# Cross-attention projections in 64-row tiles, one whole job to a group, with the maxima spread round them

### What does this kernel compute?

```python
B, S, SK, D, H, DK = 4, 512, 1024, 256, 16, 16
x = x + cross_attention(layernorm(x), ctx, ctx, mask)   # this block holds the change
x = x + ffn_block(layernorm(x))                         # causal attention over B, router, 8 experts

def cross_attention(q, k, v, mask):
    query, key, value = (split_heads(t @ w.T) for t, w in ((q, w_q), (k, w_k), (v, w_v)))
    query, key = rope(query), rope(key)
    scores = einsum("bhqd,bhkd->bhqk", query, key) / sqrt(DK)
    scores = where(mask == 0, -10000.0, scores)
    return einsum("bhqk,bhkd->bhqd", softmax(scores), value).merge_heads() @ w_o.T
```

### What was edited?

Each pair of 256-column projection jobs becomes one whole job of 512 columns, in two steps. The first, `part`, comes after the third score of a group, and the second after the fourth. In each step both 64-row halves of the array do six matmuls of 256 columns, one half into each bank of a `wide` buffer; in the second step the halves exchange banks, which adds the other half of the contraction. The 56 jobs inside the groups become 28. They leave the narrow ring, and take a wide buffer from `part` until they are emptied, in one instruction of 512 columns instead of two of 256. PLAN has half as many entries. Maxima are dealt out with weight 3 to a group with a projection and 7 to one without (usually one, and two to three). The first maximum goes ahead of the group's second score only where a group has more than one.

```diff
-PLAN = [(18, (26, 27, 28, 30), (), (3, 12), (9, 10, 11, 14, 16, 17, 18, 19), ()),
-        (None, (), (4, 5, 6, 7, 9, 10, 11, 12), (7, 16), (18, 19, 20, 22, 23, 24, 25, 27), (13, 14, 15, 16)),
-        (-6, (3, 4, 6, 7), (13, 14, 15, 16, 17, 18, 19, 20), (), (), (8, 10, 11, 12)),
-        (None, (), (), (), (), (8, 10, 11, 12))]
+PLAN = [(18, (26, 28), (), (3, 12), (9, 11, 16, 18), ()),
+        (None, (), (4, 6, 9, 11), (7, 16), (18, 20, 23, 25), (13, 15)),
+        (-6, (3, 6), (13, 15, 17, 19), (), (), (8, 11)),
+        (None, (), (), (), (), (8, 11))]
...
-        timed += [(first + (last - first) * n / (len(todo) - 2), j) for n, j in enumerate(todo[:-2])] + [(last - 0.01, todo[-2]), (last + 0.1, todo[-1])]
+        shares = [3 if g in full else 7 for g in range(first, last)]
+        upto = [sum(shares[:n + 1]) * (len(todo) - 2) / sum(shares) for n in range(len(shares))]
+        timed += [(first + next(i for i, c in enumerate(upto) if c > n + 0.45) + n / 100, j) for n, j in enumerate(todo[:-2])] + [(last - 0.01, todo[-2]), (last + 0.1, todo[-1])]
...
-        steps = [("score", 4 * g)] + [("job", j) for j in tops[:1]] + [("score", 4 * g + 1)] + [("weigh", g - 1)] * (g > 0)
-        steps += [("score", 4 * g + 2)] + [("job", j) for j in tops[1:2]] + [("score", 4 * g + 3)]
-        return steps + [("job", j) for j in tops[2:] + rest]
+        fore, tops = (tops[:1], tops[1:]) if len(tops) > 1 else ([], tops)
+        steps = [("score", 4 * g)] + [("job", j) for j in fore] + [("score", 4 * g + 1)] + [("weigh", g - 1)] * (g > 0)
+        steps += [("score", 4 * g + 2)] + [("job", j) for j in starts + tops[:1]] + [("score", 4 * g + 3)]
+        return steps + [("job", j) for j in tops[1:] + ends + rest]
...
     def in_ring(j):
-        return j[0] in ("q", "k", "v", "mxt", "score", "oP") or j[0] == "out" and j[1] < QUADS - 1
+        return j[0] in ("q", "k", "v", "mxt", "score", "oP") and not by_row_halves(j) or j[0] == "out" and j[1] < QUADS - 1
...
+            if j[0] in ("q", "k", "v", "oP"):
+                newest = wide_slot[j] = wide_slot["part", *j]
+                wide_before[j] = None
+                continue
+            n = 1 - newest if held is None else 1 - held
+            newest = wide_slot[j] = n
...
+        def product_by_row_halves(slot, swap, left, right):
+
+            passes = [(a, c, k) for a, c in ((0, 0), (0, 1), (1, 0)) for k in range(KC)]
+            for n, (a, c, k) in enumerate(passes):
+                for i in range(2):
+                    bank, rows = i ^ swap, slice(HALF * i, HALF * i + HALF)
+                    last = nc.tensor.matmul(slot[:, bank, 0:D], left(bank)(a, k)[rows], right(bank)(c, k)[rows],
+                                            start=(swap, n) == (0, 0), stop=(swap, n) == (1, len(passes) - 1))
+            return last
```

More of the change, by code:

```diff
@@ L69, in attention_order @@
         if b == 0:
-            timed += [(n + 2.2, ("q", 1, n // 2, n % 2)) for n in range(4)] + [(5.5, ("rope", 1, 2))]
+            timed += [(2 * n + 2.2, ("q", 1, n)) for n in range(2)] + [(5.5, ("rope", 1, 2))]
         if x is not None:
@@ L73, in attention_order @@
             timed += [(g + x + n, ("xn", r, n)) for n in range(QT)] + [(g + x + 6.2, ("xT", r))]
-            timed += [(g + at + 0.2, ("q", r, n // 2, n % 2)) for n, at in enumerate(q)] + [(g + q[-1] + 0.5, ("rope", r, 2))]
-        timed += [(g + at + 0.2, ("v", t, n // 4, n // 2 % 2, n % 2)) for n, at in enumerate(v)]
+            timed += [(g + at + 0.2, ("q", r, n)) for n, at in enumerate(q)] + [(g + q[-1] + 0.5, ("rope", r, 2))]
+        timed += [(g + at + 0.2, ("v", t, n // 2, n % 2)) for n, at in enumerate(v)]
         if k:
             timed += [(g + at + 0.5, ("c", t + 1, n)) for n, at in enumerate(c)]
-            timed += [(g + at + 0.2, ("k", t + 1, n // 4, n // 2 % 2, n % 2)) for n, at in enumerate(k)] + [(g + k[4 * n + 3] + 0.5, ("rope", t + 1, n)) for n in range(2)]
+            timed += [(g + at + 0.2, ("k", t + 1, n // 2, n % 2)) for n, at in enumerate(k)] + [(g + k[2 * n + 1] + 0.5, ("rope", t + 1, n)) for n in range(2)]
         if b > 0:
-            timed += [(g + 2.2, ("oT", b - 1))] + [(g + at + 0.2, ("oP", b - 1, n // 2, n % 2)) for n, at in enumerate(o)]
+            timed += [(g + 2.2, ("oT", b - 1))] + [(g + at + 0.2, ("oP", b - 1, n)) for n, at in enumerate(o)]
     for quad in range(QUADS - 1):
@@ L83, in attention_order @@
     timed += [(GROUPS - 12.8, ("oT0", B - 1)), (GROUPS - 9.5, ("oP0", B - 1))]
+    full = {int(t) for t, j in timed if j[0] in ("q", "k", "v", "oP")}
     for quad in range(1, QUADS):
@@ L86, in attention_order @@
         todo = maxes(quad)[AHEAD if quad == 1 else 0:]
-        timed += [(first + (last - first) * n / (len(todo) - 2), j) for n, j in enumerate(todo[:-2])] + [(last - 0.01, todo[-2]), (last + 0.1, todo[-1])]
+        shares = [3 if g in full else 7 for g in range(first, last)]
+        upto = [sum(shares[:n + 1]) * (len(todo) - 2) / sum(shares) for n in range(len(shares))]
+        timed += [(first + next(i for i, c in enumerate(upto) if c > n + 0.45) + n / 100, j) for n, j in enumerate(todo[:-2])] + [(last - 0.01, todo[-2]), (last + 0.1, todo[-1])]
+    whole = [(t, j) for t, j in timed if j[0] in ("q", "k", "v", "oP")]
+    timed = [(t, j) for t, j in timed if j[0] not in ("q", "k", "v", "oP")]
+    for t, j in whole:
+        timed += [(t, ("part", *j)), (t + 0.1, j)]
     timed.sort(key=lambda x: x[0])
@@ L94, in steps_of @@
         tops, rest = [[j for j in here if (j[0] == "max") == is_max] for is_max in (True, False)]
+        starts, ends = [j for j in rest if j[0] == "part"], [j for j in rest if j[0] in ("q", "k", "v", "oP")]
+        rest = [j for j in rest if j not in starts + ends]
         if g >= late:
             return [("job", ("pair", g)), ("score", 4 * g + 2), ("score", 4 * g + 3), ("weigh", g - 1)] + [("job", j) for j in rest]
-        steps = [("score", 4 * g)] + [("job", j) for j in tops[:1]] + [("score", 4 * g + 1)] + [("weigh", g - 1)] * (g > 0)
-        steps += [("score", 4 * g + 2)] + [("job", j) for j in tops[1:2]] + [("score", 4 * g + 3)]
-        return steps + [("job", j) for j in tops[2:] + rest]
+        fore, tops = (tops[:1], tops[1:]) if len(tops) > 1 else ([], tops)
+        steps = [("score", 4 * g)] + [("job", j) for j in fore] + [("score", 4 * g + 1)] + [("weigh", g - 1)] * (g > 0)
+        steps += [("score", 4 * g + 2)] + [("job", j) for j in starts + tops[:1]] + [("score", 4 * g + 3)]
+        return steps + [("job", j) for j in tops[1:] + ends + rest]
     steps = [steps_of(g) for g in range(GROUPS)]
@@ L191, in cross_attention, with by_row_halves @@
     BY_DVE = {("rope", 0, 2), ("rope", 0, 0)}
+    in_groups = {j for now in group_steps for what, j in now if what == "job"}
+    def by_row_halves(j):
+        return j[0] in ("q", "k", "v", "oP") and j in in_groups
     def turned_by_dve(j):
@@ L196, in on_pe @@
     def on_pe(j):
-        return j[0] in ("xT", "q", "k", "v", "max", "mxt", "out", "oT", "oT0", "oT1", "oP", "oP0", "oP1", "warm")
+        return j[0] in ("xT", "part", "q", "k", "v", "max", "mxt", "out", "oT", "oT0", "oT1", "oP", "oP0", "oP1", "warm")
     def on_act(j):
@@ L230, in cross_attention @@
     ring_no = {j: n for n, j in enumerate(ring)}
-    wide_slot, wide_before, held = {}, {}, None
+    wide_slot, wide_before, held, newest = {}, {}, None, 1
     for j in order:
@@ L236, in cross_attention @@
                 continue
-            n = len(wide_slot) % 2 if held is None else 1 - held
-            wide_slot[j] = n
+            if j[0] in ("q", "k", "v", "oP"):
[4 more added lines that the diff above has]
+            newest = wide_slot[j] = n
             wide_before[j] = next((i for i in reversed(list(wide_slot)[:-1]) if wide_slot[i] == n), None)
@@ L622, in job @@
                     act.wait_ge(*sets_stored(set_before(block_of)))
-                dst, src = turn_a[set_of(b, part)][:, eo, cols], slot[:, cols]
+                dst, src = turn_a[set_of(b, part)][:, eo, cols], slot[:, cols] if not by_row_halves(j) else slot[:, :, 0:D]
+                if by_row_halves(j):
+                    dst = dst.rearrange("p (i n) -> p i n", i=2)
             elif kind == "v":
@@ L630, in job @@
                 kts = range(4 * g + 2 * n, 4 * g + 2 * n + 2)[slice(j[4], j[4] + 1) if j[4:] else slice(0, 2)]
-                dst, src = vaug[b % 2][:, kts.start:kts.stop, :, 0:DK], slot[:, columns(j[4:])].rearrange("p (k h d) -> p k h d", k=len(kts), h=H)
+                dst = vaug[b % 2][:, kts.start:kts.stop, :, 0:DK]
+                if by_row_halves(j):
+                    src = slot[:, :, 0:D].rearrange("p k (h d) -> p k h d", h=H)
+                else:
+                    src = slot[:, columns(j[4:])].rearrange("p (k h d) -> p k h d", k=len(kts), h=H)
             else:
@@ L805, in _ @@
             elif kind == "oP":
-                b, n, i = j[1:]
-                xb = xt[:, QT * b + 2 * n + i, :]
```

(27 more changed lines are left out.)

### What does the profiler show before the change?

The page is one execution under the profiler, slowest core; times in us unless marked ns, Lnnn a source line. Parts: engine busy times, 40 slices in busy tenths (PEclk is TensorE's granted clock), DMA queues, the critical chain, the costliest instruction groups (busy, mean ns, idle before and its releaser), DMA issues. The chain is left out here.

```text
span 779.9 us, 13563 instructions
## 1 busy us (share of the span) xinstructions
PE 698.6 (90%) x4426; PEld 432.9 (56%) x4426; DVE 556.5 (71%) x919; ACT 494.3 (63%) x984; POOL 355.0 (46%) x262
## 2 busy tenths in 40 slices
PE   2278999999999999999999999889785789999996
PEld 2265444444444434444333343767664779999995
DVE  4998787888778788878988953579971425555553
ACT  2032587887777787777776778556561056767673
POOL 4947754955020590569399500000255413544444
PEclk9779799999999999999999999999996699999999
DMA  9675278488575652388788500499247156633321
GB/s 263 213 251 166 113 255 264 129 266 295 192 221 144 193 193 82 116 256 272 238 281 274 193 3 1 120 391 314 48 119 267 55 110 141 109 37 35 39 28 21
DMA packets 59719, 130.73 MB, mean 168 GB/s; under 512 B 8868, under 2 KB 26308, under 8 KB 58196
## 3 DMA queue, kind: packets, MB, share of 16 engines
q1 hardware_dynamic: 33364, 72.86, 28.2%
q0 software_dynamic: 16848, 35.95, 18.2%
q10 hardware_dynamic: 9440, 21.06, 9.1%
HBM read 80.80 MB, written 69.39 MB: 193 GB/s over the span
## 5 line engine op out<-in xcount | busy, mean ns | idle before, releaser
L781 DVE TENSOR_REDUCE mx<-wide 128x2 f32<-128x1024 f32 x256 | 307.3, 1223 | 58.5 <-PE wide L935 57.0
L643 ACT ACTIVATE probs<-narrow 128x512 f32<-128x512 f32 x492 | 265.5, 599 | 76.2 <-PE narrow L974 74.6
L974 PE MATMUL narrow<-qst,kst 51*128 51x512 f32 x492 | 186.4, 452 | 0.7 <-ACT probs L643 0.2
L935 PE MATMUL wide<-kst,qst 49*128 49x512 f32 x512 | 170.6, 458 | 9.2 <-DVE mx L781 6.6
L974 PEld LDWEIGHTS narrow<-qst,kst 51*128 51x128 f32 x492 | 79.8, 187 | 133.4 <-ACT probs L643 52.9
L989 PE MATMUL values<-probs,vaug 128*17 128x512 f32 x1024 | 136.4, 605 | 1.4 <-ACT probs L643 0.8
L1739 POOL DMA_INDIRECT out<-res,token x39 | 61.0, 1563 | 91.5 <-DMA out<-res,token 60.0
L935 PEld LDWEIGHTS wide<-kst,qst 49*128 49x128 f32 x512 | 70.4, 189 | 21.3 <-DVE mx L781 13.7
L1271 POOL DMA_DIRECT2D out<-xt x4 | 5.5, 1376 | 116.2 <-DVE xt L1466 116.2
L1764 ACT ACTIVATE h_hi<-narrow 128x512 fp32r<-128x512 f32 x39 | 23.4, 599 | 41.3 <-PE narrow L1844 40.3
L1278 POOL DMA_INDIRECT list_rows<-lists,rows_to x32 | 32.0, 999 | 29.9 <-DVE rows_to L1536 21.1
(11 more groups left out here) (291 smaller groups left out, 1358.8 us busy)
## 6 DMA issues: line engine op xcount, KB each, us to landing
list_rows<-in_w ACTq DMA_DIRECT2D x56, 342.0 KB, 6.0
kst<-k_pieces SPq DMA_DIRECT2D x14, 784.0 KB
k_pieces<-turn_a SPq DMA_DIRECT2D x16, 512.0 KB, 4.4
w_hi<-w_hi SPq DMA_DIRECT2D x16, 512.0 KB
w_lo<-w_lo SPq DMA_DIRECT2D x16, 512.0 KB
turn_a<-in_w POOLq DMA_DIRECT2D x11, 512.0 KB, 5.4
w_hi<-turn_b POOLq DMA_DIRECT2D x11, 512.0 KB, 3.0
w_lo<-turn_a POOLq DMA_DIRECT2D x11, 512.0 KB, 4.5
```

The costliest lines, as they stand in the source:

```text
L643: nc.scalar.activation(probs[:, n % NP, :], score_bank(n), ACT.Exp, scale=DK ** -0.5).then_inc(exp_done, 1)
L781: last = nc.vector.tensor_reduce(mx[quad % 2][:, qt, :, hp, kh], slot[:, :, :], axis=AX.X, op=ALU.max)
L935: last = nc.tensor.matmul(slot[:, i, :], qst[u % 3][r:r + R_MAX, h, P * qt:P * qt + P], kst[u % 3][r:r + R_MAX, h, 512 * kh:512 * kh + 512 ...
L974: nc.tensor.matmul(score_bank(n), kst[u % 3][r:r + R_ALL, h, P * kt:P * kt + P], qst[u % 3][r:r + R_ALL, h, :], start=True, stop=True).the ...
```

### What were the times without the change?

| what | before |
|---|---|
| times of three runs | 786.57, 785.7, 777.11 us |
| profiled execution, its own time and span | 781.65 us, 779.9 us |
| mean granted clock | 0.953 of full |
| busy over the span | PE 698.6, DVE 556.5, ACT 494.3, POOL 355.0 us |
| stretch 140 to 180 us | PE 39.98, DVE 33.32, ACT 32.82 of 40 us, clock 1.00 |
| stretch 220 to 260 us | PE 40.00, DVE 32.94, ACT 30.22 of 40 us, clock 1.00 |
| stretch 340 to 380 us | PE 39.91, DVE 33.49, ACT 31.35 of 40 us, clock 1.00 |
| waits of PE, 100 to 440 us | 3.9 us in all, on DVE |

### What happened to the run time?

The kernel now needs 4.7% more time.

The kernel after takes 820.62 us (median of ten runs, 815.71 to 823.77) where the kernel before takes 784.69 us (ten runs, 777.11 to 786.57): ratio 1.0472, 95% interval 1.0432 to 1.0512. It is 36 us slower, and outside the predicted range.

What follows compares the result with a forecast made beforehand. TensorE was taken to bound the kernel between 100 and 440 us; of the 21 us it saves, VectorE would let through 0.35 us a job, 28 x 0.35 = 10 us, giving 776 us, range 765 to 789.

Steps and rivals of the forecast that it cites:

- the saving on TensorE: Projection jobs: twelve pairs at 0.12 us, 1.44 against 1.80, plus 0.4 at mode changes; 0.76 us for each of 28 jobs.
- the step from that saving to the time: Pairs of groups, one with a whole job: VectorE gives only part of TensorE's 21 us; 6.1 us against 6.4.
- two waits of 0.6 us: Pair of groups with a whole job: twice the next maximum waits for the buffer just reduced, about 0.6 us each.
- "saving" of 0.35 us a job: Net gain taken for each of 28 whole jobs after VectorE's limit: 28 x 0.35 = 10 us.
- the way to slower: Groups with three maxima: held buffer stalls TensorE ahead of scores, 0.25 us on 28 pairs, 793 us; slower by over 2% 0.11.

### Why was the prediction wrong?

The forecast was 776 us, from 785.7, and the kernel after took 820.6.

**The main cause.** The whole projections and the maxima share two wide buffers, and they take turns in them. A whole projection holds one buffer from its first step until ScalarE has emptied it, some 2.9 us. All maxima of that time go through the other buffer, one after another: matmuls, then a reduction of 1.22 us on VectorE, then the matmuls again. VectorE stands while the buffer is refilled, TensorE while it is reduced. VectorE's idle time ahead of the 256 reductions rose from 58.5 to 95.9 us, by 37.4 us, where the kernel lost 36 us and the reductions themselves took the same time (307.3 and 304.6 us); 29.6 us of the rise lie in the groups with a projection and right behind them. Two runs put a price on the sharing alone: the kernel before, with nothing changed but that its old half jobs wrote into the wide buffers, took 800.8 us beside 786.0, and the kernel after, with its maxima dealt evenly and the order on GpSimd put right, still took 800.6 beside 784.9. That is 15 to 16 us of the 36.

**The second cause, as large.** The rest of the loss came mostly with the uneven dealing of the maxima. With them dealt evenly again, and nothing else undone, the kernel took 805.4 us (ratio 1.0223, where it was 1.0472): 15 to 20 us less. The dealing took 25 maxima out of the 28 groups with a projection. There that saved little, as those groups are long by the held buffer anyway: 3.94 us (median) with one maximum, 4.17 with two. The groups that received them lengthened by more: 2.97 us with three maxima, and even those with two take 2.88 where 2.65 was usual.

**Right: the saving on TensorE.** The prediction took 0.12 us for 256 columns in both halves and about 0.76 us saved for each of 28 whole jobs, 21 us. The trace has the 0.12 us. With the product alone put back to full height the kernel took 839.0 us, 14 to 18 us more, and a group with a whole job took 4.75 instead of 3.94 us, 0.81 us. The Trainium skill, TensorEngine Tiling (Array Packing), PSUM Bottleneck, says that tiling speeds up TensorE but not the emptying of PSUM, which after a fourfold speedup may become the limit. The trace of the kernel after agrees in so far as the matmuls of the maxima (not those of the faster product) wait 18.6 us for buffers that VectorE reduces at 1.22 us each.

**Wrong: the step from that saving to the time.** The prediction saw the held buffer, for about 2.5 us, and gave it two waits of 0.6 us for a group with a whole job and its neighbour: 4.9 + 1.2 = 6.1 us, against 6.4 for two old groups. This is the term that was mis-sized, and its sign with it. In the trace VectorE stands 1.44 us while the first step of the product goes ahead of the maximum, then 0.60 and 0.65 us: 2.7 us in all, and four reductions take 7.5 us. Over all 28 jobs it stands 70.8 us in such groups and right behind them, 2.5 us a job (7.9 us of it is the one stop for GpSimd, below), where it stood 41.2 us round the 56 old half jobs. By medians a group with a whole job and one with three maxima take 3.94 + 2.97 = 6.9 us. A "saving" of 0.35 us a job was a loss of about 0.45. It is a loss with the dealing undone too (6.83 us against 6.46).

**Wrong: the way to slower was too cheap.** The prediction named buffers that stall TensorE in groups with three maxima, at 793 us. The way was right in part, but it counted 0.25 us for a pair of groups and no loss for the plain groups further off. Those slowed as well, since the uneven dealing left the groups without a job more than two maxima on average: with the rope on GpSimd put back, the 94 groups without a job took 307.5 us, and 286.3 once the dealing was even too, while the 28 with a job went the other way only from 119.9 to 125.1.

**Missed: the order on GpSimd.** The shorter plan moved one rope ahead of a context split. TensorE stood 4.65 us for that split, and the granted clock, 1.00 before the stop, was 0.52 in the six microseconds behind it. With the rope alone behind the split again the kernel took 814.7 us, so this cost some 6 us (8.5 by the two kernels' ratios to the kernel before, 1.0364 and 1.0472). The prediction never went through what follows from the plan's new positions on the other engines.

**What was not it.** It was not that TensorE met the stop ahead of its second score: with that maximum moved behind the values, in a kernel that took 800.6 us, it took 811.6, the stop came one maximum later (0.85 us), and VectorE stood 1.47 us ahead of it. Nor is it the clock in the main: with even dealing and the order on GpSimd put right the stretch of the scores lasted 413.4 us at a granted clock of 0.992, longer than the 399.0 us at 0.987 before. In the kernel after the clock there was 0.973; if all of that stretch went by TensorE's clock, the difference would be worth about 6 us, an estimate, part of it behind the stop for the split.

**What stays open.** Whether the losses by the rope and by the dealing add: undone together they gave 800.6 us (ratio 1.0216, 1.014 to 1.0292), where the dealing alone gave 1.0223, so with even dealing the rope's price doesn't show. And of the dealing's 15 to 20 us it is not known how much is due to the number of maxima in a group, and how much to the single maximum of a group with a job standing behind the third score; the run with even dealing undid both.

### What carries over to other kernels?

When work moves from one set of buffers to another, price it by the turn-round of the buffers it now shares, and not only by the engine that makes it: with two buffers, one held for 2.9 us means that producer and consumer of the other take turns. VectorE was busy 83% of a stretch here (33 of 40 us) and fed from only two buffers, and that left no room: what it stood in some groups was not made up in their neighbours. Taking a reduction out of a group that is long for another reason gains little there (4.17 to 3.94 us) and costs more where it goes. And when entries of a shared plan are thinned out, every engine's order has to be gone through again for the places that are computed from them.

### What did the runs show that was not expected?

- TensorE busy nearly 100% and VectorE busy 83% looked like a clear limit at TensorE. A saving of 0.81 us a job on TensorE, shown by two kernels that differ in nothing else, and a cost in the turn-round of the buffers are both there, and the second is larger.
- Two 64-row matmuls of 256 columns, one in each half of the array and into different banks, start every 0.12 us, as one full-height matmul of 256 columns does, although each half has its own weights to load.
- One stop of 4.65 us on TensorE was followed by a granted clock of 0.52, near the 1.2 GHz level, in the window from 155 to 161 us, and 1.00 (2.4 GHz) behind it. The clock had been 1.00 from 145 to 150 us.
